# Row maxima of attention scores in single-bank turns over four PSUM banks, their rows by bfloat16 transposes

## The diff under test

A product for maxima still takes two banks, but each bank is now reduced by an instruction of its own, and a rows turn takes one bank. Slots rotate over banks 0 to 3: a slot waits until VectorE is done with the slot four before it. The maxima of two head pairs are turned by 128x128 bfloat16 transposes into one bank read as bfloat16, where before 64x64 matmuls wrote float32 into two banks. In cross1 the rows of group 1 no longer come directly behind its maxima, but between the maxima of group 2. `TURNS_MADE` and one entry of `FILLS` have new numbers.

```diff
@@ -42,6 +42,7 @@
 
 FRONT_FILLS = (8, 1, 2, 0, 2, 0, 0, 0, 0, 5, 6, 0)
 PIECES_FIRST = 3
+TURN_BANKS = 4
 TAIL_FILLS = ((0, 0, 0), (0, 1, 1), (0, 2, 0))
 NORM_FILLS = ((9, 3, 5), (10, 0), (3, 9, 2, 6), (1,))
 RAW = 2
@@ -93,7 +94,6 @@
         self.v_ps = s("v_ps")
         self.v_ready = s("v_ready")
         self.max_ps = s("max_ps")
-        self.max_cell = s("max_cell")
         self.row_ps = s("row_ps")
         self.turn_done = s("turn_done")
         self.score_ps = s("score_ps")
@@ -159,6 +159,7 @@
 
 
         PS = ctx.enter_context(nc.psum_tensor("PS", [P, 8, BANK], F32))
+        PSB = PS[:].bitcast(BF16)
         heads = AttentionSemaphores(sem)
         A = [Phase(0, "cross0", SQ, SK // P, sem, heads, "key", ISQ),
              Phase(1, "self", OWN, SQ // P, sem, heads, None, ISQ),
@@ -302,9 +303,9 @@
         DVE_MOVED = ((1, 1, 1, 1, 1, 1, 1, 1, 1, 1, 1, 1, 1, 1, 1, 1, 1, 1, 1, 1, 1, 1, 1, 1),
                      (1, 1, 1, 1, 1, 1, 1, 1),
                      (0, 0, 0, 0, 0, 0, 0, 0, 0, 0, 0, 0))
-        TURNS_MADE = ((7, 8, 9, 10, 12, 13, 15, 16, 18, 19, 21, 22, 23, 23, 24, 24),
-                      (4, 7, 8, 8),
-                      (4, 5, 7, 9, 11, 11, 12, 12))
+        TURNS_MADE = ((7, 8, 9, 11, 12, 14, 15, 17, 18, 20, 21, 23, 23, 24, 24, 24),
+                      (4, 6, 8, 8),
+                      (5, 6, 8, 9, 11, 12, 12, 12))
         VALUES_MADE = ((0, 0, 0, 0, 1, 1, 2, 2, 3, 3, 4, 4, 5, 5, 6, 8),
                        (0, 1, 2, 4),
                        (0, 0, 0, 2, 4, 4, 5, 8))
@@ -312,7 +313,7 @@
                      (4, 6, 8, 8),
                      (7, 11, 16, 16))
         ROWS_LATE = (1, 1, 1)
-        ROWS_AT_ONCE = (0, 0, 2)
+        ROWS_AT_ONCE = (0, 0, 1)
 
         def head_rows(j):
@@ -353,6 +354,18 @@
 
         TURNS = [turns(i) for i in range(3)]
 
+        def slots(i, n):
+
+            return sum(2 if what == "max" else 1 for what, _, _ in TURNS[i][:n])
+
+        def turn_banks(i, n):
+
+            return [s % TURN_BANKS for s in range(slots(i, n), slots(i, n + 1))]
+
+        def rows_done(i, g):
+
+            return slots(i, TURNS[i].index(("rows", g, 0)) + 1)
+
         MASKS_AFTER_ROWS = False
 
         def score_place(i, s):
@@ -362,7 +375,7 @@
             return (4, 5, 7)[s % 3]
 
         TOKENS_EARLY = 2
-        FILLS = {(0, 0): 3, (0, 2): 3, (0, 5): 1, (0, 6): 1, (0, 9): 3, (0, 11): 1, (0, 15): 1, (1, 0): 2, (1, 2): 2, (2, 1): 3, (2, 2): 4}
+        FILLS = {(0, 0): 3, (0, 2): 3, (0, 5): 1, (0, 6): 1, (0, 9): 1, (0, 11): 1, (0, 15): 1, (1, 0): 2, (1, 2): 2, (2, 1): 3, (2, 2): 4}
         VALUE_BANK = (6, 6, 6, 3)
         TOKEN_BANK = ((0, 1, 2, 6), (0, 1, 2, 6), (2, 7, 0, 1))
         FREE_BANKS = {12: 0, 13: 1, 14: 4, 15: 5}
@@ -768,27 +781,25 @@
             def maxima(i, n, g, b):
 
                 a = A[i]
-                at = n % 2 * 2
                 dve.wait_ge(a.max_ps, g * a.maxima + b + 1)
-                if a.mask == "full":
-                    for j in range(2):
-                        V.tensor_tensor_reduce(out=junk[:, at + j, :], in0=PS[:, at + j, :], in1=mask_qk[:], scale=1.0, scalar=LOWEST,
+                for j, bank in enumerate(turn_banks(i, n)):
+                    column = ROW_MAX + HALF * j
+                    if a.mask == "full":
+                        V.tensor_tensor_reduce(out=junk[:, bank, :], in0=PS[:, bank, :], in1=mask_qk[:], scale=1.0, scalar=LOWEST,
                                                op0=ALU.add, op1=ALU.max,
-                                               accum_out=mst[:, g, b, ROW_MAX + HALF * j:ROW_MAX + HALF * j + 1]).then_inc(a.turn_done if j else a.max_cell, 1)
-                elif a.keys == BANK:
-                    V.tensor_reduce(mst[:, g, b, ROW_MAX:P:HALF], PS[:, at:at + 2, :], AX.X, ALU.max).then_inc(a.turn_done, 1)
-                else:
-                    V.tensor_reduce(mst[:, g, 0:2, ROW_MAX:P:HALF].rearrange("p a j -> p j a"),
-                                    PS[:, at:at + 2, :].rearrange("p j (a k) -> p j a k", k=a.keys),
-                                    AX.X, ALU.max).then_inc(a.turn_done, 1)
+                                               accum_out=mst[:, g, b, column:column + 1]).then_inc(a.turn_done, 1)
+                    elif a.keys == BANK:
+                        V.tensor_reduce(mst[:, g, b, column:column + 1], PS[:, bank, :], AX.X, ALU.max).then_inc(a.turn_done, 1)
+                    else:
+                        V.tensor_reduce(mst[:, g, 0:2, column], PS[:, bank, :].rearrange("p (a k) -> p a k", k=a.keys),
+                                        AX.X, ALU.max).then_inc(a.turn_done, 1)
 
             def max_rows(i, n, g):
 
                 a = A[i]
                 dve.wait_ge(a.row_ps, g + 1)
-                q = Qop[i][:, g * a.pairs:(g + 1) * a.pairs, :].rearrange("p a (t j w) -> p j (a t) w", j=2, w=HALF)
-                at = n % 2 * 2
-                rows = PS[:, at:at + 2, 0:a.pairs * a.nq // 2].rearrange("p j (c w) -> p j c w", w=HALF)
+                q = Qop[i][:, g * a.pairs:(g + 1) * a.pairs, :].rearrange("p a q -> p (a q)")
+                rows = PSB[:, turn_banks(i, n)[0], 0:a.pairs * a.nq]
                 V.tensor_tensor(q, rows, q, ALU.add).then_inc(a.turn_done, 1)
 
             def normalise(i, u):
@@ -1080,22 +1091,20 @@
 
                 a = A[i]
                 what, g, b = TURNS[i][n]
-                at = n % 2 * 2
-                if n >= 2:
-                    pe.wait_ge(a.turn_done, n - 1)
-                else:
-                    for j in range(2):
-                        bank_left(i, at + j)
-                    if n == 1:
+                banks, left = turn_banks(i, n), slots(i, n + 1) - TURN_BANKS
+                if left > 0:
+                    pe.wait_ge(a.turn_done, left)
+                if left <= 0 or slots(i, n) < TURN_BANKS:
+                    for bank in banks:
+                        bank_left(i, bank)
+                    if max(banks) >= 2:
 
                         pe.wait_ge(a.v_ready, a.nk)
-                keep_warm(FILLS.get((i, n), 0), at + 1)
+                keep_warm(FILLS.get((i, n), 0), banks[-1])
                 if what == "rows":
-                    pe.wait_ge(a.turn_done, max(m for m in range(n) if TURNS[i][m][:2] == ("max", g)) + 1)
+                    pe.wait_ge(a.turn_done, slots(i, max(m for m in range(n) if TURNS[i][m][:2] == ("max", g)) + 1))
                     for c in range(a.pairs * a.qt):
-                        for j in range(2):
-                            last = mm(PS[:, at + j, c * HALF:(c + 1) * HALF], mst[head_rows(j), g, c, :],
-                                      identb[head_rows(j), head_rows(j)], start=True, stop=True)
+                        last = nc.tensor.transpose(PSB[:, banks[0], c * P:(c + 1) * P], mst[:, g, c, :], identb[:])
                     last.then_inc(a.row_ps, 1)
                     return
                 if b == 0:
@@ -1104,7 +1113,7 @@
                     pair, q = divmod(b * a.per_bank + c, a.qt)
                     pair += g * a.pairs
                     for j in range(2):
-                        last = mm(PS[:, at + j, c * a.keys:(c + 1) * a.keys], Qop[i][head_rows(j), pair, q * P:(q + 1) * P],
+                        last = mm(PS[:, banks[j], c * a.keys:(c + 1) * a.keys], Qop[i][head_rows(j), pair, q * P:(q + 1) * P],
                                   Kop[i][head_rows(j), pair, :], start=True, stop=True)
                 last.then_inc(a.max_ps, 1)
@@ -1115,14 +1124,14 @@
                 banks = [score_place(i, s) for s in (2 * n, 2 * n + 1)]
                 kt = t * a.tiles
                 if i != 2 or t == 0 and MASKS_AFTER_ROWS:
-                    pe.wait_ge(a.turn_done, TURNS[i].index(("rows", g, 0)) + 1)
+                    pe.wait_ge(a.turn_done, rows_done(i, g))
                 for j, bank in enumerate(banks):
                     s = 2 * n + j
                     earlier = [m for m in range(s) if score_place(i, m) == bank]
                     if earlier:
                         pe.wait_ge(a.exp_done, earlier[-1] + 1)
                     elif bank < 4:
-                        pe.wait_ge(a.turn_done, len(TURNS[i]) - (bank < 2))
+                        pe.wait_ge(a.turn_done, max(u for u in range(slots(i, len(TURNS[i]))) if u % TURN_BANKS == bank) + 1)
                     else:
                         bank_left(i, bank)
                     if a.mask == "full":
@@ -1159,7 +1168,7 @@
                     pe.wait_ge(a.o_ready, a.u0 + u)
                 elif t == 0:
 
-                    pe.wait_ge(a.turn_done, len(TURNS[i]))
+                    pe.wait_ge(a.turn_done, slots(i, len(TURNS[i])))
                 for kt in range(t * a.tiles, (t + 1) * a.tiles):
                     for h in range(HU):
                         c, p = divmod(h // 2, a.pairs)
```

## The program it belongs to

```python
x = x + L0_xattn(layernorm(x), ctx_1024, mask over keys)     # 256 queries x 512 keys, "cross0"
x = x + L0_ffn(layernorm(x))                                 # self-attention 128 own queries x 256 keys, "self"; mixture of 8 experts
x = x + L1_xattn(layernorm(x), ctx_1024, mask per query)     # 128 own queries x 512 keys, "cross1"
x = x + L1_ffn(layernorm(x))                                 # mixture of 8 experts, top 1
...
attn = jnp.where(padding_mask[:, None, None, :], attn, -jnp.inf)
p = jax.nn.softmax(attn, axis=-1)                            # 16 heads of width 8
ctx = jnp.einsum('bhij,bjhd->bihd', p, v)
```

## The kernel as it stood

| what | value |
|---|---|
| time, median of 3 (range) | 138.93 us (138.88 to 139.52) |
| the profiled execution's own time | 139.11 us |
| its span, slowest core (all cores) | 137.3 us (136.5 to 137.3) |
| busy: TensorE matmul, VectorE, ScalarE | 119.7, 79.9, 76.1 us |
| granted TensorE clock, mean of the cores | 0.910 to 0.923 |
| 28 to 46 us (cross0, 18.00 us): PE, DVE, ACT busy | 15.38, 14.83, 15.22 us; clock 1.00 |
| 56 to 66 us (self, 10.00 us): PE, DVE, ACT busy | 8.24, 7.61, 6.57 us; clock 1.00 |
| 96 to 115 us (cross1, 19.00 us): PE, DVE, ACT busy | 17.99, 11.16, 9.86 us; clock 0.81 |

### Profiler output for the unedited kernel

One profiled execution on the slowest core, in us unless ns is written; L12 is line 12 of the kernel. 1 busy time (PEld: TensorE's weight loads), 2 busy tenths in 40 slices (PEclk: granted clock), 3 DMA queues, 4 the chain that ended last, 5 costly groups with the idle time before them and its releaser, 6 DMA issues.

```text
span 137.3 us, 3038 instructions; the slowest of 8 cores (136.5 to 137.3 us)
## 1 busy us (share of the span) xinstructions
PE 119.7 (87%) x1160; PEld 71.7 (52%) x1170; DVE 79.9 (58%) x220; ACT 76.1 (55%) x182; POOL 32.5 (24%) x70
## 2 busy tenths in 40 slices
PE   7898788879886969896778999996989999999993
PEld 2465332323323434553433999542336457999992
DVE  1406858899996225369544756436988133687400
ACT  4276389988888722467740660134366741599600
POOL 8879989930000002090001000200000001000000
PEclk9999999999999999999999988888888888888887
DMA  3779975000000000002599998000000000000000
GB/s 56 193 144 236 282 190 178 4 0 5 0 2 0 5 0 0 0 5 116 112 139 166 389 322 303 33 0 2 0 5 0 0 5 0 5 2 0 0 0 19
DMA packets 7486, 10.02 MB, mean 73 GB/s; under 512 B 680, under 2 KB 4784, under 8 KB 7472
## 3 DMA queue, kind: packets, MB, share of 16 engines
q1 hardware_dynamic: 7056, 9.44, 26.6%
q10 hardware_dynamic: 416, 0.39, 0.8%
HBM read 9.37 MB, written 0.46 MB: 72 GB/s over the span
## 4 chain that ended last, share of the span: by engine, by line
PE 62%; DVE 20%; ACT 9%; issue 4%; DMA 3%; DVEq 0%; ACTq 0%
PE PS L1005 10%; PE PS L1311 9%; DVE mst L779 8%; PE PS L1167 7%; PE PS L1333 7%; PE PS L1107 5%; PE PS L1142 5%; ACT prob L573 4%; DVE junk L775 4%; PE PS L1326 3%; DMA pack_fold<-in_fold 3%; DVE mst L781 3%; PE PS L1060 2%; PE PS L1180 2%; PE PS L1133 1%
## 5 line engine op out<-in xcount | busy, mean ns | idle before, releaser
L573 ACT ACTIVATE prob<-PS 128x512 f32<-128x512 f32 x56 | 30.6, 596 | 11.9 <-PE PS L1142 11.7
L1005 PE MATMUL PS<-warm 128*128 128x512 bf16 x90 | 26.8, 418 | 2.3 <-POOL warm L437 0.9
L419 POOL TENSOR_TENSOR rs<-mv,minus_half 128x1 f32<-128x1 f32 (+1 forms) x5 | 2.9, 581 | 76.3 <-DVE mv L701 76.3
L779 DVE TENSOR_REDUCE mst<-PS 128x2 bf16<-128x1024 f32 x16 | 19.1, 1228 | 3.1 <-PE PS L1107 3.0
L1005 PEld LDWEIGHTS PS<-warm 128*128 128x128 bf16 x100 | 10.0, 108 | 12.4 <-issue 5.2
L1167 PE MATMUL PS<-prob,Vop 128*9 128x128 f32 (+1 forms) x320 | 15.7, 329 | 0.3 <-ACT prob L573 0.3
L1107 PE MATMUL PS<-Kop,Qop 64*128 64x512 bf16 (+1 forms) x64 | 11.0, 367 | 3.4 <-DVE mst L781 1.0
L1142 PE MATMUL PS<-Qop,Kop 64*128 64x128 bf16 (+1 forms) x160 | 11.3, 246 | 2.7 <-ACT prob L573 2.0
L1311 PE MATMUL PS<-xT,w1s 128*128 128x128 f32 x80 | 12.1, 301 | 0.0
L615 ACT ACTIVATE hid<-PS,w1s 128x128 f32<-128x128 f32 x40 | 10.9, 360 | 1.5 <-PE PS L1311 1.4
L1311 PEld LDWEIGHTS PS<-xT,w1s 128*128 128x128 f32 x80 | 11.0, 214 | 0.1
(11 more groups left out here) (212 smaller groups left out, 177.3 us busy)
## 6 DMA issues: line engine op xcount, KB each, us to landing
w1s<-in_w SPq DMA_DIRECT2D x1, 2064.0 KB, 13.1
w2s<-in_w SPq DMA_DIRECT2D x1, 2048.0 KB, 19.3
w1s<-in_w SPq DMA_DIRECT2D x1, 1032.0 KB, 10.9
w2s<-in_w SPq DMA_DIRECT2D x1, 1024.0 KB, 14.8
Kop<-kept_k SPq DMA_DIRECT2D x12, 64.0 KB
pack_middle_rows<-in_middle_rows SPq DMA_DIRECT2D x1, 584.0 KB, 9.6
pack_middle<-in_middle SPq DMA_DIRECT2D x1, 448.0 KB, 7.8
kept_k<-kparts SPq DMA_DIRECT2D x1, 384.0 KB, 2.3
```

The source lines that it names most:

```text
L573: S.activation(prob[:, u % 2, (2 * k + s % 2) * BANK:(2 * k + s % 2 + 1) * BANK], PS[:, score_place(i, s), :], ACT.Exp, scale=a.exp_scale) ...
L779: V.tensor_reduce(mst[:, g, b, ROW_MAX:P:HALF], PS[:, at:at + 2, :], AX.X, ALU.max).then_inc(a.turn_done, 1)
L1005: mm(PS[:, bank, :], repeated(P), repeated(BANK), start=True, stop=True)
```

## On the chip

The kernel now needs 1.6% more time.

The changed kernel takes 141.00 us (median of 4, 140.87 to 141.42), the kernel before 138.91 us (138.72 to 139.52): ratio 1.0156, 95% interval 1.013 to 1.0183. It is slower by about 2.1 us, on the side that I had put as the less likely one.

What follows compares the result with a forecast made beforehand. The prediction took VectorE to set the pace in cross0. It summed 1.4 - 1.3 - 0.3 - 0.4 - 0.1 = -0.7 us, taking 138.93 us to 138.2 us, with a range of 137.0 to 139.3 us.

Steps and rivals of the forecast that it cites:

- VectorE sets the pace of cross0: In cross0, head groups stand 2.85 us apart, 2.36 us maxima and 0.42 us addition, so VectorE idles only 0.07 us net.
- Splitting adds 20 x 0.07 = 1.4 us: Cross0's 16 and self's 4 reductions of 1024 columns (1.19 us) each become two of 512 (1.26 us), all on VectorE's chain.
- Earlier products save 1.3 us in cross0 and 0.3 us in self: TensorE fills a bank while VectorE reads the pair's other half, so most of VectorE's 0.16 us wait per turn goes.
- Two constant matmuls fewer save 0.1 us: Two constant matmuls fewer ahead of one turn were to give perhaps 0.1 us.
- Cross1 saves 0.4 us: In cross1, maxima fill the 0.43 us in which VectorE waits for group 1's rows, counted as 0.4 us saved.
- The rival: Reductions at 0.7 us each, earlier products colliding with score steps, half the savings: 140.7 us at worst; slower by over 0.5%: 0.16.

## Afterwards

### Why the prediction was wrong

**The main cause** is the new order of TensorE's turns, cross0's first. The changed kernel took 141.00 us where the one before took 138.91. With the new order alone, on the old banks, the kernel took 141.15 us against 138.63; with the new banks and all old orders 139.24 us. With cross0's order alone put back in the changed kernel, cross0 gave back 1.0 of its 1.4 us. In cross0 the order puts a product for maxima between a value product and the next score step. There TensorE and ScalarE hand work to each other in a loop (scores, exponential, scores, values, turned maxima), and whatever TensorE does in it counts in full: three constant matmuls of 0.32 us added there to the kernel before cost 1.00 us of stage, the same three placed where TensorE waits for an exponential in any case 0.12 us.

**"VectorE sets the pace of cross0": the step that failed.** I read it from groups 2.85 us apart of which VectorE worked 2.78. But the score steps of the same kernel follow each other after 2.64 us at 35 to 38 us: VectorE had started ahead of them and was using up its lead. From the end of its addition to the score step that needs it, 0.56 us were left at 33 us (32.99 to 33.55) and 0.29 us at 41.5 us (41.53 to 41.82), so cross0 was nearly over before VectorE could hold it up. The profile's own chain goes through VectorE's maxima until 41.2 us, so the reading was not baseless; the other path, through TensorE and ScalarE, was within 0.03 us of it, and the sum of the forecast had no term for it. With VectorE's work per group unchanged (2.36 + 0.42 before, 2.49 + 0.29 us after), cross0 grew from 33.7 to 35.1 us and the distance of score steps from 2.64 to 3.02 us. A list of what VectorE gains and loses could not give that. I never laid the new `TURNS_MADE` out as TensorE's order of instructions, which would have shown the product's new place.

**"Splitting adds 20 x 0.07 = 1.4 us": right in kind, no cost on the path.** Per group of cross0 the maxima took 2.49 us in place of 2.36. The addition of the turned maxima, which I had left at 0.42 us, fell to 0.288 us, which pays for it exactly. By the Trainium skill, "VectorE: DVE Perf Modes", section "Why PSUM operands drop a tier", an operand in PSUM caps an operation at a mode of two 16-bit elements per cycle, and at one element for float32; the trace agrees, 421 ns with float32 rows and 288 ns with bfloat16 rows for the same 256 elements.

**"Earlier products save 1.3 us in cross0 and 0.3 us in self": cross0 missed, self put too small.** VectorE's waits for products did shrink in cross0 (3.1 to 2.0 us), but off the path, and its waits for turned maxima over the whole kernel grew from 3.5 to 5.4 us. Self, net of the split, became 0.39 us shorter (0.60 us with the new banks and the old orders); I had put 0.3 us less 4 x 0.07, which is next to nothing.

**"Two constant matmuls fewer save 0.1 us": not seen.** With the new banks and cross0's old order, cross0 took 34.14 us with the two left out and 34.08 us with them.

**"Cross1 saves 0.4 us": wrong.** The 0.43 us wait for group 1's rows is gone, yet the stage is 0.94 us longer at the slow clock. At the full clock the new order alone costs 0.61 us there (20.64 against 20.03), the new banks alone 0.39 us (20.42), both together 0.59 us (20.62): the two costs don't add. The banks' part goes with a first masked maximum that begins 0.37 us later on each core, in every kernel with the new banks and in none with the old ones. What delays it isn't settled: its product, its operands and the instruction are the same.

**What I priced at nothing: the turning of the maxima.** Four 64x64 matmuls held TensorE 0.07 us, two 128x128 transposes hold it 0.21 us, and they stand on the loop. With the new banks and all old orders the score steps stood 2.80 us apart in place of 2.64 and cross0 stayed 0.34 us longer. That the transposes cause this is argued from the timeline and not shown: they were never run apart from the new banks. The Trainium skill, "TensorE: Matmul & The Clock Gate", section "The mechanism", says that matmuls on different tiles of the array overlap; the trace agrees for the 64-row matmuls of the kernel before, four of which take 0.23 us from first to last and let the next score step in after 0.07 us.

**The rival was there and too cheap.** I had written that earlier products might collide with score steps in TensorE's queue, at 139.7 to 140.7 us, and gave slower 0.16. The collision came; the measured 141.0 us lies beyond that range. I had priced it as savings that fail to come, and not as time added to a loop (0.23 us a group). The rest of its price, reductions of 0.7 us each, did not come (0.62 us in a row), and it was added up wrongly: two at 0.7 us in place of one at 1.19 are 0.21 us more, not 0.14, so by its own numbers the worst case was 142.1 us.

### What to carry to other kernels

When a change renumbers an order of issue, write out the engine's new sequence for one steady period and mark which instructions stand in the loop that other engines close; the same 0.32 us matmul costs 0.32 us in it and almost nothing beside it. An engine that is busy 2.78 of 2.85 us is not proof of the pace, and neither is its place in the chain that ended last when a second path ends within 0.03 us of it: measure the distance between the consumer's steps too. Test such a reading with dummy work placed once on and once off the suspected loop.

### What the runs showed of the hardware

- An addition of 128x256 elements with its PSUM operand in bfloat16 took 288 ns, in float32 421 ns.
- A maximum over 512 float32 columns of PSUM took 686 ns alone and 2.49 / 4 = 0.62 us in a row of four; over 1024 columns 1228 ns and 1.18 us. Splitting in two costs 0.06 us.
- Two bfloat16 transposes of 128x128 keep the next matmul back for 0.21 to 0.22 us, four 64x64 matmuls mostly for 0.07 us (once for 0.17).
- Cores of one launch differ in the granted clock: with the kernel before, cores that stayed at 1.00 (2.4 GHz) had spans of 131.2 us, cores that fell to about 0.81 at some 80 us, with TensorE in dense matmuls of the experts, 136.5 us. Cores of one die differ in this too: in the changed kernel's profile two of the four cores of die 0 fell and two did not. In some cores the clock fell to 1.2 GHz for 3.4 us in cross0 as well, with a cross0 of 35.3 in place of 34.1 us, and on one core of the changed kernel for 17 us, with a cross0 of 40.6 us.
